# Attention with scores by rows and by columns in place of a turned P, and the sums turned in 32x32 blocks on VectorE

## The chip, the cores and the metric

One core of a Trainium2 chip runs the whole kernel. The metric is the device time of one execution in microseconds; the times shown are of several executions, and the profile is of one. The core's engines are TensorE (PE in the profile, its weight loads PEld), VectorE (DVE), ScalarE (ACT), GpSimd (POOL) and SyncE (SP); each works off its own queue in order, and they wait for one another at semaphores.

## What is computed

Four layers follow one another on x of 2 x 1024 tokens and 512 features, all in float32: a Mamba block, a feed-forward on half of the tokens, attention, and a mixture of experts. The change lies in the third, which is

```python
qkv = jnp.einsum('bsd,od->bso', x, w_project)
...
att = jnp.einsum('bhqd,bhkd->bhqk', q, k) / math.sqrt(HEAD_DIM)
causal = jnp.triu(jnp.ones((s, s), dtype=bool), k=1)
att = jnp.where(causal[None, None, :, :], jnp.float32(-1000000000.0), att)
att = jax.nn.softmax(att, axis=-1)
out = jnp.einsum('bhqk,bhkd->bhqd', att, v)
out = jnp.transpose(out, (0, 2, 1, 3)).reshape(b, s, d)
return jnp.einsum('bsd,od->bso', out, w_out)
```

with 16 heads of 32 features, 1024 positions in each of two batches, and the residual added outside.

## The kernel before

The kernel is a row of blocks, one function each, with a barrier between blocks and scratch tensors in memory: `project_in`, `selective_scan`, `mix_out`, `rank_tokens`, `select_ffn`, `attend_in`, `attend`, `attend_out`, `shared_ffn`, `route_tokens`, `experts`, `combine`. Inside a block each engine has its own program, and every wait is written out.

`attend_in` leaves q and k turned (features by tokens, each as a first fp32r part and a rest) in `s_q` and `s_k`, and v by tokens in `s_v`. `attend` (L1244) loops over four groups of four heads (`NHG`, `pe.Fori`), in each over the two batches, in each over eight tiles of 128 queries and four heads: 64 units a group. For a unit, TensorE makes the scores of 128 queries by up to 1024 keys (`score`, L1356; a product over 128 rows, which hold the four combinations of first part and rest). VectorE adds the mask, scales, and finds the least of the negated scores (`bound`, L1455). ScalarE takes the exponential and the row's sum (L1417). TensorE turns P in blocks of 128x128 (`turn`, L1369), VectorE and ScalarE copy the turned blocks out of PSUM (L1483, L1435). Once four heads are through, TensorE weighs v with the turned P, the four heads in four column groups of the array (`weigh`, L1382); ScalarE copies the turned output (L1423), TensorE turns it back (L1388), VectorE inverts four sums a row and multiplies (L1464, L1470). Two score buffers (`NS = 2`) and a lead of two units (`AHEAD`) set how far the engines run apart.

SP loads q, k (eight loads of 512 KB, each to 32 partitions and four heads) and v for a group and batch (`load`, L1306, L1308), and stores the output by tokens (`store`, L1314). Ahead of the loop it issues the loads of the first batch, the mask and the identity (L1318, L1319), then the loads of the second batch; behind it the weights of the next blocks (`late_weights`, L1327). GpSimd stores zeros into `s_xs` (31 stores of 512 KB, L1339), one behind the other from the block's start on.

`attend_out` (L1489) loads the output by tokens in chunks of 512 (`load_o`, L1517), turns it on TensorE (`turn`, L1555; four turns of 16 blocks, three of them in the middle of another chunk's products), splits it in a first part on ScalarE (L1579) and a rest on VectorE (L1601), multiplies it with `w_o` in three fp32r products per block (`exact_product`, L120), adds x, and normalises for the next block.

Of the kernel before, what the change touches and what calls it, by code (L numbers as in the profile page):

```python
# [6 lines left out]
F32R = mybir.dt.float32r  # L7
BF16 = mybir.dt.bfloat16
# [1235 lines left out]
def attend(nc, a, late_weights):  # L1244
# [4 lines left out]

    R, NS, AHEAD = 4, 2, 2
    UQ = HG
    UB = NQT * UQ
    U = B * UB
    LATE = NQT // 2 * UQ
    NORM = 4  # L1260
    NPT = 2 * HG
# [3 lines left out]
    with Scope(nc, "att") as s:  # L1265
        ident = s.sb("ident", [P, P])
        mask = s.sb("mask", [P, L])
        q = s.sb("q", [P, B, HG, L])
        kT = s.sb("kT", [P, B, HG, L])
        v_rows = s.sb("v_rows", [P, B, NQT, P])  # L1270
        sm = s.sb("sm", [P, R, L])
        low = s.sb("low", [P, R])
        p = s.sb("p", [P, R, L])
        pT = s.sb("pT", [P, NPT, NQT, P])
        total = s.sb("total", [P, NORM, HG])
        oT = s.sb("oT", [P, 2, P])
        rec = s.sb("rec", [P, 2, HG])
        o = s.sb("o", [P, B, NQT, HG, HD])
        zeros = s.sb("zeros", [P, Z_ROWS // P, D])
        ps_s = s.ps("ps_s", [P, NS, L])  # L1280
        ps_t = s.ps("ps_t", [P, 2, 4, P])
        ps_o = s.ps("ps_o", [P, 2, 512])
        oT_ok, o_full = (s.sem(n) for n in ("oT_ok", "o_full"))
        consts, s_full, low_ok, exp_ok, t0_full, t1_full, e0_ok, e1_ok, pv_ok, rec_ok, norm_ok, z_ok = (s.sem(n) for n in (
            "consts", "s_full", "low_ok", "exp_ok", "t0_full", "t1_full", "e0_ok", "e1_ok", "pv_ok", "rec_ok", "norm_ok", "z_ok"))
        w_in = s.sem("w_in")
        z_out = s.pool_dma_sem("z_out")
        g_in, o_out = s.sems("g_in", B), s.sems("o_out", B)
        block = s.block()
        G_LOADS = 2 * P // HD + 1  # L1290

        def unit(u):
            return u // UB, u % UB // UQ, u % UQ

        def late(i, u):

            return i * B * LATE + (u // UB) * LATE + (u % UB - LATE)

        @block.sync
        def _(sp):  # L1300
            def load(group, b):
                part = slice(b * L, (b + 1) * L)
                for n in range(P // HD):
                    r = slice(n * HD, (n + 1) * HD)
                    for dst, name, which in ((q, "s_q", n // 2), (kT, "s_k", n % 2)):
                        sp.dma_start(dst[r, b, :, :], a[name][bass.ds(group, 1), which, :, part].rearrange(  # L1306
                            "g (h d) t -> d (g h) t", d=HD)).then_inc(g_in[b], 16)
                sp.dma_start(v_rows[:, b, :, :],  # L1308
                             a["s_v"][part, bass.ds(group * P, P)].rearrange("(t p) n -> p t n", p=P)).then_inc(g_in[b], 16)

            def store(group, b):

                s.hold(sp, norm_ok, Z + (group * B + b + 1) * NQT + NORM)
                sp.dma_start(a["s_o"][b * L:(b + 1) * L, bass.ds(group * P, P)].rearrange("(t p) n -> p t n", p=P),  # L1314
                             o[:, b, :, :, :].rearrange("p t h d -> p t (h d)")).then_inc(o_out[b], 16)

            load(0, 0)
            sp.dma_start(mask[:, :], a["c_mask"]).then_inc(consts, 16)  # L1318
            sp.dma_start(ident[:, :], a["c_ident"]).then_inc(consts, 16)  # L1319
            load(0, 1)  # L1320
            with sp.Fori(0, NHG - 1) as i:
                for b in range(B):
                    store(i, b)
                    load(i + 1, b)

            for w, name in late_weights:
                sp.dma_start(w[:, :, :], a[name].rearrange("(k p) n -> p k n", p=P)).then_inc(w_in, 16)  # L1327
            for b in range(B):
                store(NHG - 1, b)
            for b in range(B):  # L1330
                sp.wait_ge(o_out[b], Z + NHG * 16)
            sp.wait_ge(w_in, Z + len(late_weights) * 16)

        @block.gpsimd
        def _(pool):
            nc.gpsimd.memset(zeros[:, :, :], 0.0).then_inc(z_ok, 1)
            pool.wait_ge(z_ok, Z + 1)
            with pool.Fori(0, N_TILES * SLOT_TILE // Z_ROWS) as i:
                nc.gpsimd.dma_start(rows(a["s_xs"], i * Z_ROWS, Z_ROWS), zeros[:, :, :]).then_inc(z_out, 16)  # L1339
            pool.wait_ge(z_out, N_TILES * SLOT_TILE // Z_ROWS * 16)  # L1340

        @block.tensor
        def _(pe):
            pe.wait_ge(consts, Z + 32)
            with pe.Fori(0, NHG) as i:

                def score(u):
                    b, t, h = unit(u)
                    if u % UB == 0:
                        pe.wait_ge(g_in[b], Z + (i + 1) * G_LOADS * 16)  # L1350

                    pe.wait_ge(low_ok, Z + i * U + u + 1)
                    keys = (t + 1) * P
                    for k in range(0, keys, 512):
                        n = min(512, keys - k)
                        last = nc.tensor.matmul(ps_s[:, u % NS, k:k + n], q[:, b, h, t * P:(t + 1) * P].bitcast(F32R),  # L1356
                                                kT[:, b, h, k:k + n].bitcast(F32R), start=True, stop=True)
                    last.then_inc(s_full, 1)

                def turn(u):  # L1360
                    b, t, h = unit(u)
                    pe.wait_ge(exp_ok, Z + i * U + u + R + 1)
                    for half in range(t // 4 + 1):
                        if half == 0:
                            pe.wait_ge(e0_ok, Z + i * U + u + R)
                        else:
                            pe.wait_ge(e1_ok, Z + late(i, u))
                        for k in range(4 * half, min(4 * half + 4, t + 1)):
                            last = nc.tensor.transpose(ps_t[:, half, k % 4, :], p[:, u % R, k * P:(k + 1) * P], ident[:, :])  # L1369
                        last.then_inc((t0_full, t1_full)[half], 1)  # L1370

                def weigh(n):
                    b, t = n // NQT, n % NQT

                    pe.wait_ge(norm_ok, Z + i * B * NQT + n + NORM - 1)
                    pe.wait_ge(e0_ok, Z + i * U + (n + 1) * UQ + R)
                    if t >= 4:
                        pe.wait_ge(e1_ok, Z + late(i, n * UQ) + UQ)
                    for k in range(t + 1):
                        for h in range(HG):  # L1380
                            c = slice(h * HD, (h + 1) * HD)
                            last = nc.tensor.matmul(ps_o[c, t % 2, 0:P], v_rows[:, b, k, c], pT[:, (n * UQ + h) % NPT, k, :],  # L1382
                                                    start=(k == 0), stop=(k == t))
                    last.then_inc(pv_ok, 1)
# [1056 lines left out]
```

## Time and profile before

| | us |
|---|---|
| median of 3 executions | 3154.43 (3152.57 to 3164.01) |
| the profiled execution | 3155.07 |
| its span | 3153.3 |
| attention, first to last instruction on the engines | 1979 to 2422 |
| projection behind it, first DMA to its last one | 2428 to 2503 |

The span is the time from the first to the last instruction of the profiled execution. A row names an engine, a line of the kernel, what it writes and reads, how often, and the busy time; a busy TensorE counts the whole length of a matmul, its tail included, so the distance between the starts of two matmuls in the timeline tells what one costs in a stream. The granted clock (PEclk) is a share of TensorE's 2.4 GHz; 0.50 is the lower level of 1.2 GHz.

### The profile page before, as it was taken

How to read it: one execution, taken by the hardware profiler on the slowest of the kernel's cores; microseconds unless marked ns; L12 is line 12 of the kernel's file. 1: busy time of each engine (PE TensorE's matmuls, PEld its weight loads, DVE VectorE, ACT ScalarE, POOL GpSimd, SP SyncE). 2: the span in 40 equal slices, each digit the busy share in tenths (PEclk: the TensorE clock that was granted, in tenths of full speed). 3: DMA queues.
4: the chain of work that ended last, by engine and by line, in shares of the span. 5: the costliest groups of instructions: out<-in, count | busy, mean ns of one | idle time of the engine just before them, and what ended most of it. 6: DMA issues, size and time to landing. Idle time of an engine off the chain costs nothing. (4 is left out here: it accounts for less than half of the span.)

```text
span 3153.3 us, 37163 instructions
## 1 busy us (share of the span) xinstructions
PE 2301.9 (73%) x11073; PEld 1429.5 (45%) x11073; DVE 1956.2 (62%) x2492; ACT 1082.4 (34%) x1724; POOL 963.3 (31%) x549
## 2 busy tenths in 40 slices
PE   7999566666666666673599495788887699259992
PEld 3444222222222222262455374555655577149991
DVE  4777599999999999866100341777876521324443
ACT  3545233333323323231111110556665121036661
POOL 1111276666666666402100202000000021233345
PEclk9999889989989989986799797889988889679996
DMA  3443577667567667265300447654542511367776
GB/s 138 155 157 145 182 227 220 203 192 231 175 193 216 190 211 225 99 218 218 121 27 10 151 177 268 238 108 91 108 127 80 197 62 41 127 220 284 279 267 247
DMA packets 252372, 537.89 MB, mean 171 GB/s; under 512 B 20564, under 2 KB 83300, under 8 KB 251588
## 3 DMA queue, kind: packets, MB, share of 16 engines
q1 hardware_dynamic: 240084, 494.68, 48.4%
q0 software_dynamic: 12144, 41.43, 3.4%
q8 instruction: 74, 1.21, 0.2%
q14 instruction: 70, 0.57, 0.1%
HBM read 376.46 MB, written 159.57 MB: 170 GB/s over the span
## 5 line engine op out<-in xcount | busy, mean ns | idle before, releaser
L596 POOL TENSOR_TENSOR scan_inp<-scan_du,scan_b_bc 128x1024 f32<-128x1024 f32 x256 | 601.1, 2352 | 373.8 <-DVE scan_h L611 311.9
L611 DVE TENSOR_TENSOR_SCAN scan_h<-scan_decay,scan_inp 128x1024 f32<-128x1024 f32 x256 | 582.1, 2279 | 36.4 <-POOL scan_inp L596 36.0
L673 PE MATMUL scan_ps_y<-scan_hc,scan_ident 128*128 128x512 f32 x1024 | 513.7, 626 | 76.2 <-DVE scan_y L623 76.2
L582 ACT ACTIVATE scan_decay<-scan_delta,scan_a_cur 128x1024 f32<-128x1024 f32 x256 | 286.2, 1118 | 639.8 <-DVE scan_h L611 639.7
L655 PE MATMUL scan_ps_c<-scan_cs,scan_sel 96*128 96x512 bf16 x512 | 160.5, 396 | 269.3 <-DVE scan_hc L635 236.7
L635 DVE TENSOR_TENSOR scan_hc<-scan_h,scan_ps_c 128x1024 f32<-128x1024 f32 x256 | 306.1, 1196 | 46.6 <-PE scan_ps_c L655 46.6
L673 PEld LDWEIGHTS scan_ps_y<-scan_hc,scan_ident 128*128 128x128 f32 x1024 | 203.3, 200 | 256.6 <-issue 137.3
L655 PEld LDWEIGHTS scan_ps_c<-scan_cs,scan_sel 96*128 96x128 bf16 x512 | 34.3, 100 | 478.0 <-DVE scan_hc L635 421.9
L1417 ACT ACTIVATE att_p<-att_sm,att_low 128x128 f32<-128x128 f32 (+7 forms) x256 | 199.2, 778 | 128.9 <-DVE att_low L1455 126.0
L1455 DVE CUSTOM_DVE_ANT_0 att_sm<-att_ps_s,att_mask 128x128 f32<-128x128 f32 (+7 forms) x256 | 192.3, 751 | 58.4 <-PE att_ps_s L1356 58.2
L1369 PE MATMUL att_ps_t<-att_ident,att_p 128*128 128x128 f32 x1152 | 191.3, 289 | 49.7 <-DVE att_pT L1483 35.7
L2230 DVE TENSOR_TENSOR moe_wgu_lo<-moe_wgu,moe_wgu_hi 128x1024 fp32r<-128x1024 f32 x62 | 73.2, 1222 | 209.0 <-ACT moe_wgu_hi L2155 209.0
L1483 DVE COPY att_pT<-att_ps_t 128x512 f32<-128x512 f32 (+3 forms) x256 | 150.8, 589 | 66.9 <-PE att_ps_t L1369 63.1
L1777 POOL TENSOR_TENSOR shr_xT_lo<-shr_xT,shr_xT_hi 128x512 fp32r<-128x512 f32 x16 | 20.5, 1314 | 550.0 <-ACT shr_xT_hi L1748 550.0
L1356 PE MATMUL att_ps_s<-att_kT,att_q 128*128 128x512 f32 (+3 forms) x384 | 142.9, 431 | 59.7 <-DMA att_ident<-in_c_ident 45.4
L1369 PEld LDWEIGHTS att_ps_t<-att_ident,att_p 128*128 128x128 f32 x1152 | 129.2, 144 | 117.0 <-issue 50.3
L273 PE MATMUL proj_ps_a<-proj_xnT,proj_w_in 128*128 128x512 f32 x320 | 142.6, 605 | 2.8 <-ACT proj_z L371 2.1
L273 PE MATMUL proj_ps_v<-proj_xnT,proj_w_in 128*128 128x512 f32 x288 | 129.2, 598 | 9.6 <-DVE proj_c_res L432 9.6
L2214 POOL TENSOR_TENSOR moe_wd_lo<-moe_wd,moe_wd_hi 128x1024 fp32r<-128x1024 f32 x31 | 74.4, 2400 | 199.0 <-ACT moe_wd_hi L2176 199.0
L1041 DVE TENSOR_TENSOR ffn_y<-ffn_ps_y,ffn_b 128x512 f32<-128x512 f32 x8 | 5.5, 691 | 201.0 <-PE ffn_ps_y L1008 201.0
L1008 PE MATMUL ffn_ps_y<-ffn_w,ffn_hT 128*128 128x512 f32 x256 | 110.4, 593 | 1.6 <-ACT ffn_hT L1026 1.6
L1356 PEld LDWEIGHTS att_ps_s<-att_kT,att_q 128*128 128x128 f32 x384 | 68.4, 206 | 91.3 <-issue 68.0
(286 smaller groups left out, 4467.6 us busy)
## 6 DMA issues: line engine op xcount, KB each, us to landing
scan_b_bc<-s_b SPq DMA_DIRECT2D x256, 512.0 KB, 10.6
att_q<-s_q SPq DMA_DIRECT2D x32, 512.0 KB, 13.2
att_kT<-s_k SPq DMA_DIRECT2D x32, 512.0 KB, 15.1
s_xs<-att_zeros POOLq DMA_DIRECT2D x31, 512.0 KB, 27.4
moe_xs<-s_xs SPq DMA_DIRECT2D x31, 512.0 KB, 5.6
moe_wgu<-in_wg SPq DMA_DIRECT2D x31, 512.0 KB, 4.3
moe_wgu<-in_wu SPq DMA_DIRECT2D x31, 512.0 KB, 5.1
moe_wd<-in_wd SPq DMA_DIRECT2D x31, 512.0 KB, 4.3
```

Source lines behind the costliest of these rows:

```text
L273: last = nc.tensor.matmul(dst, w_in[:, k, m * P:(m + 1) * P], xnT[:, ch, k, :], start=(k == 0), stop=(k == KD - 1))
L582: nc.scalar.activation(decay[:, n % RD, :], delta[:, b, :], ACT.Exp, scale=a_cur[:, b, n:n + 1]).then_inc(exp_ok, 1)
L596: nc.gpsimd.tensor_tensor(inp[:, n % R, :], du[:, b, :], b_bc[:, k, :], ALU.mult).then_inc(inp_ok, 1)
L611: nc.vector.tensor_tensor_scan(h[:, n % NH_, :], decay[:, n % RD, :], inp[:, n % R, :], 0.0, ALU.mult, ALU.add).then_inc(scan_ok, 1)
L635: nc.vector.tensor_tensor(hc[:, n % R, :], h[:, n % NH_, :], ps_c[:, :], ALU.mult).then_inc(hc_ok, 1)
L655: last = nc.tensor.matmul(ps_c[:, half * 512:half * 512 + 512], sel[:, n % 4, :], cs[:, b, n // 4, half * 512:half * 512 + 512], start=Tru ...
L673: last = nc.tensor.matmul(ps_y[:, half * 512:half * 512 + 512], ident[:, :], hc[:, n % R, half * 512:half * 512 + 512], start=(n == 0), st ...
L1356: last = nc.tensor.matmul(ps_s[:, u % NS, k:k + n], q[:, b, h, t * P:(t + 1) * P].bitcast(F32R), kT[:, b, h, k:k + n].bitcast(F32R), start ...
L1369: last = nc.tensor.transpose(ps_t[:, half, k % 4, :], p[:, u % R, k * P:(k + 1) * P], ident[:, :])
L1417: nc.scalar.activation(p[:, u % R, 0:keys], sm[:, u % R, 0:keys], ACT.Exp, bias=low[:, u % R:u % R + 1], scale=-1.0, accum_out=total[:, t ...
L1455: nc.vector.tensor_tensor_reduce(sm[:, u % R, 0:keys], ps_s[:, u % NS, 0:keys], mask[:, L - keys:L], -SCALE, HIGH, ALU.add, ALU.min, low[: ...
L1483: nc.vector.tensor_copy(pT[:, u % NPT, 0:n, :], ps_t[:, 0, 0:n, :]).then_inc(e0_ok, 1)
```

## The change

`attend` is written anew. The unit of work becomes a quad: four heads of one group `c` and one batch half `b`, eight in all. Scores are made twice. `tile` makes them by rows (queries on partitions) into two banks `ps_a`, and VectorE takes from each only the greatest (`largest`), with no write of the scores that is used later. `make_shift` turns the maxima into two rows of shifts per head (first part and rest, negative); TensorE turns them (`turn_rows`), ScalarE copies them (`read_rows`), SP writes them into rows 96 and 97 of q (`place_rows`), and k has ones there. `score` then makes the scores by columns (keys on partitions) over 98 rows, shift included, adds the mask on the diagonal by a bf16 product of mask and identity, and ScalarE's exponential is P turned already. `weigh` makes the weighted values and, with a matrix of ones, the sums, each 32 times; `normalise` turns the sums in 32x32 blocks on VectorE, inverts 16 columns, turns them back from a broadcast, and multiplies. The output leaves turned, so `s_o` holds features by tokens, and `attend_out` has no turns.

A quad has 48 jobs (12 steps of 128 keys by four heads, of 512 to 128 queries). The row scores of the next quad are spread over the jobs 7 to 47 of this one; its own last six come with jobs 0 to 5, its second half's shift with job 6, which is needed from job 16 on. Loads are 24 DMAs of 128 KB a quad, to 32 partitions each. The stores of zeros wait on normalising, three at a time. The late weights are loaded in the last quad.

```diff
+    NS, NA, NO = 2, 2, 2
+    STEPS = [(half, k) for half in range(NCH) for k in range(TT * (half + 1))]
+    JOBS = len(STEPS) * HG
+    TILES = [(h, t, 0) for h in range(HG) for t in range(TT)]
+    TILES += [(h, t, part) for h in range(HG) for t in range(TT, NQT) for part in range(2)]
+    N_LOW = HG * TT
+    TAIL = 6
...
+            def load(c, b):
                 part = slice(b * L, (b + 1) * L)
...
+                for h in range(HG):
+                    for dst, name, parts in ((q, "s_q", (0, 0, 1)), (kT, "s_k", (0, 1, 0))):
+                        for n, which in enumerate(parts):
+                            sp.dma_start(dst[n * HD:(n + 1) * HD, b, h, :],
+                                         a[name][bass.ds(c, 1), which, h * HD:(h + 1) * HD, part].rearrange("g d t -> (g d) t")).then_inc(qk_in[b][h], 16)
...
+            def place_rows(c, b, half):
+
+                s.hold(sp, rows_ok, Z + (c * B + b) * NCH + half + 1)
+                for h in range(HG):
+                    sp.dma_start(q[K_ROWS:K_ALL, b, h, half * CH:(half + 1) * CH],
+                                 shift_rows[2 * h:2 * h + 2, b, half, :]).then_inc(shift_in[b][half], 16)
...
+            def quad(c, b, before, after):
+                g = c * B + b
+                if after:
+
+                    s.hold(sp, s_full, Z + g * JOBS)
+                    load(*after)
+
+                    s.hold(sp, pv_ok, Z + g * len(STEPS) * 2)
+                    load_v(*after)
+                else:
+                    for w, name in late_weights:
+                        sp.dma_start(w[:, :, :], a[name].rearrange("(k p) n -> p k n", p=P)).then_inc(w_in, 16)
+                place_rows(c, b, 1)
+                if before:
+                    store(*before)
+                if after:
+                    place_rows(*after, 0)
...
+            with pool.Fori(0, N_Z // PER) as i:
+
+                s.hold(pool, norm_ok, Z + NO + i + 1)
+                for n in range(PER):
+                    nc.gpsimd.dma_start(rows(a["s_xs"], (i * PER + n) * Z_ROWS, Z_ROWS), zeros[:, :, :]).then_inc(z_out, 16)
...
+            def weigh(c, b, step, sums):
...
+                for h in range(HG):
+                    r = slice(h * HD, (h + 1) * HD)
+                    dst = (ps_l if sums else ps_o)[r, half, lo:hi]
+                    last = nc.tensor.matmul(dst, ones[:, :] if sums else v_rows[:, b, kb, r], p[:, step % 2, h, lo:hi],
+                                            start=(kb == 0), stop=(kb == (half + 1) * TT - 1))
+                last.then_inc(pv_ok, 1)
...
+            def quad(c, b, before, after):
+                for k in range(JOBS):
+                    step, h = k // HG, k % HG
+                    if k == 0:
+                        pe.wait_ge(shift_in[b][0], Z + (c + 1) * HG * 16)
+                    if k == TT * HG:
+                        pe.wait_ge(shift_in[b][1], Z + (c + 1) * HG * 16)
+                    score(c, b, k)
+                    if k < TAIL:
+                        tile(c, b, AHEAD + k)
+                    if k == TAIL:
+                        turn_rows(c, b, 1)
+                    if after:
+                        for j in tiles_ahead(k):
+                            if j == N_LOW:
+                                turn_rows(*after, 0)
+                            tile(*after, j)
+                    last = (c, b, step - 1) if step else before and (*before, len(STEPS) - 1)
+                    if last and h % 2:
+                        weigh(*last, h == 3)
...
+                nc.vector.transpose(sums[:, :], ps_l[:, half, :]).then_inc(turned_ok, 1)
+                dve.wait_ge(turned_ok, Z + g * NCH + half + 1)
+                nc.vector.reciprocal(inv[:, :], sums[:, :].rearrange("p (n r) -> p n r", r=HD)[:, :, 0]).then_inc(inv_ok, 1)
+                dve.wait_ge(inv_ok, Z + g * NCH + half + 1)
+                nc.vector.transpose(rec[:, :], inv[:, :].unsqueeze(2).to_broadcast([P, CH // HD, HD])).then_inc(rec_ok, 1)
+                dve.wait_ge(rec_ok, Z + g * NCH + half + 1)
+                dve.wait_ge(o_out[b], Z + c * 16)
+                nc.vector.tensor_tensor(oT[:, b, half * CH:(half + 1) * CH], ps_o[:, half, :], rec[:, :], ALU.mult).then_inc(norm_ok, 1)
```

In `attend_out`:

```diff
-            turn(0, 0, 1)
             pe.wait_ge(w_ok, Z + KD)
             def chunk(i, ch, more, more_2):
                 g = i * NCH + ch
-                pe.wait_ge(t_read, Z + (g + 1) * KD + NT)
+                pe.wait_ge(o_ok, Z + (g + 1) * KD)
                 for t in range(TT):
-                    if t == TURN_AT and more:
-                        turn(g + 1, 1 - ch, i + ch + 1)
```

## Rows read from the trace of the kernel before

**Rows 1.** Windows: length, busy us (count) by engine, granted clock, DMA share, GB/s

```profile
core 0: us, PE busy (x) PEld busy (x) DVE busy (x) ACT busy (x) POOL busy (x), PEclk, DMA share, GB/s
1979.00:2422.00 443.00, 374.75 (x3904) 261.28 (x3904) 348.31 (x895) 279.15 (x708) 0.00 (x0) 0.93 0.45 114
```

**Rows 2.** Waits in attention: who for whom, us in total, times, longest us

```profile
ACT att_p L1417 <- DVE att_low L1455: 126.0, 188, 1.8
...
PE att_ps_s L1356 <- DMA att_ident<-in_c_ident: 45.4, 1, 45.4
PE att_ps_t L1369 <- DVE att_pT L1483: 35.7, 111, 0.5
```

**Rows 3.** Groups by line and shape in attention: busy us, mean ns, idle before

```profile
L1483 DVE COPY att_pT<-att_ps_t 128x512 f32<-128x512 f32 x160 | 110.1, 688 | 34.0 <-PE att_ps_t L1369 33.0
...
L1455 DVE CUSTOM_DVE_ANT_0 att_sm<-att_ps_s,att_mask 128x512 f32<-128x512 f32 x32 | 21.8, 682 | 0.0
...
L1435 ACT COPY att_pT<-att_ps_t 128x512 f32<-128x512 f32 x32 | 18.5, 578 | 9.7 <-PE att_ps_t L1369 9.7
...
L1455 DVE CUSTOM_DVE_ANT_0 att_sm<-att_ps_s,att_mask 128x128 f32<-128x128 f32 x32 | 9.2, 289 | 58.4 <-PE att_ps_s L1356 58.2
```

**Rows 4.** Timeline, TensorE's pitches and one hand-over: start us, length us, instruction

```profile
2115.91 1.08 PE L1382 MATMUL att_ps_o<-att_pT,att_v_rows 128*32 128x128 f32 x32
...
2142.19 1.06 PE L1369 MATMUL att_ps_t<-att_ident,att_p 128*128 128x128 f32 x8 [0.38 <-DVE att_pT L1483]
...
2142.86 0.69 DVE L1483 COPY att_pT<-att_ps_t 128x512 f32<-128x512 f32 x1 [0.60 <-PE att_ps_t L1369]
...
2145.51 1.95 PE L1382 MATMUL att_ps_o<-att_pT,att_v_rows 128*32 128x128 f32 x64
...
2455.06 0.39 PE L120 MATMUL att_out_ps<-att_out_w_hi,att_out_oT_lo 128*128 128x512 f32 x1
...
2455.29 0.39 PE L120 MATMUL att_out_ps<-att_out_w_hi,att_out_oT_hi 128*128 128x512 f32 x1
```

**Rows 5.** Windows with loads under way, behind a loop's turn and at the start

```profile
1995.00:2000.00 5.00, 4.51 (x45) 2.93 (x44) 4.54 (x14) 3.05 (x8) 0.00 (x0) 1.00 1.03 410
...
2204.00:2208.00 4.00, 2.61 (x7) 1.52 (x7) 1.96 (x9) 2.66 (x11) 0.00 (x0) 0.50 1.01 206
...
2212.00:2216.00 4.00, 3.72 (x27) 2.23 (x25) 3.20 (x11) 2.23 (x7) 0.00 (x0) 0.50 1.04 214
```

**Rows 6.** DMA issues: KB, median us to landing; and SP's issues in the timeline

```profile
att_ident<-in_c_ident SPq DMA_DIRECT2D x1, 64.0 KB, 18.9
att_out_ident<-in_c_ident SPq DMA_DIRECT2D x1, 64.0 KB, 1.9
...
2042.82 0.60 SPq L1306 DMA_DIRECT2D att_q<-s_q  x1
...
2045.36 0.39 SPq L1308 DMA_DIRECT2D att_v_rows<-s_v  x1
```

**Rows 7.** Groups by line and shape elsewhere in the kernel; a fill from the timeline

```profile
L1923 DVE RECIPROCAL route_aff<-route_aff 128x256 f32<-128x256 f32 x1 | 1.8, 1753 | 0.0
...
L1976 DVE TENSOR_REDUCE route_ex_f<-route_cmp_t 128x31 f32<-128x496 f32 x1 | 0.7, 669 | 0.0
...
L1940 DVE RECIPROCAL route_wsum<-route_wsum 128x16 f32<-128x16 f32 x1 | 0.3, 253 | 0.0
...
1941.90 0.95 POOL L1336 MEMSET att_zeros<- 128x1024 f32 x1 [166.09 <-POOLq L93]
```

**Rows 8.** Groups by line in the projection: the turns, with TensorE's waits ahead of them

```profile
L1555 PE MATMUL att_out_ps_t<-att_out_ident,att_out_o 128*128 128x128 f32 x64 | 11.5, 334 | 18.0 <-DMA att_out_o<-s_o 12.5 <-DVE att_out_oT_lo L1601 5.6
```

**Rows 9.** Timeline of the projection's start: its first turn, its first products

```profile
2434.53 1.94 PE L1555 MATMUL att_out_ps_t<-att_out_ident,att_out_o 128*128 128x128 f32 x8 [12.48 <-DMA att_out_o<-s_o]
...
2440.39 0.80 PE L120 MATMUL att_out_ps<-att_out_w_hi,att_out_oT_hi 128*128 128x512 f32 x1 [1.40 <-DVE att_out_oT_lo L1601]
...
2443.86 0.40 PE L120 MATMUL att_out_ps<-att_out_w_hi,att_out_oT_lo 128*128 128x512 f32 x1
```

More of the change, by code:

```diff
@@ L1289, in attend, with span, over_quads @@
+        v_in, o_out = s.sems("v_in", B), s.sems("o_out", B)
+        shift_in = [s.sems(f"shift_in{b}_", NCH) for b in range(B)]
         block = s.block()
[L1290 to L1297, printed above, removed]
+        def span(step):
+            half, k = STEPS[step]
+            return max(0, k * P - half * CH), CH
+        def over_quads(eng, quad):
+            quad(0, 0, None, (0, 1))
+            with eng.Fori(0, NHG - 1) as c:
+                quad(c, 1, (c, 0), (c + 1, 0))
+                quad(c + 1, 0, (c, 1), (c + 1, 1))
+            quad(NHG - 1, 1, (NHG - 1, 0), None)
@@ L1299, in _, with tiles_ahead, ring @@
+        AHEAD = len(TILES) - TAIL
+        width = [CH - span(k // HG)[0] for k in range(JOBS)]
+        upto = lambda k: AHEAD * sum(width[TAIL + 1:k + 1]) // sum(width[TAIL + 1:])
+        def tiles_ahead(k):
+            return range(upto(k - 1), upto(k)) if k > TAIL else range(0)
+        def ring(j):
+            return j + (j >= N_LOW)
         @block.sync
         def _(sp):
-            def load(group, b):
+            def load(c, b):
                 part = slice(b * L, (b + 1) * L)
[L1303 to L1309, printed above, removed]
@@ L1342, in _ @@
+            for n in range(N_Z // PER * PER, N_Z):
+                nc.gpsimd.dma_start(rows(a["s_xs"], n * Z_ROWS, Z_ROWS), zeros[:, :, :]).then_inc(z_out, 16)
+            pool.wait_ge(z_out, N_Z * 16)
         @block.tensor
         def _(pe):
-            pe.wait_ge(consts, Z + 32)
[L1345 to L1384, printed above, removed]
-                def turn_back(n):
-                    pe.wait_ge(oT_ok, Z + i * B * NQT + n + 1)
-                    nc.tensor.transpose(ps_o[:, n % 2, P:2 * P], oT[:, n % 2, :], ident[:, :]).then_inc(o_full, 1)
-                for u in range(AHEAD + 1):
-                    score(u)
-                for u in range(U):
-                    if u + AHEAD + 1 < U:
-                        score(u + AHEAD + 1)
-                    turn(u)
-                    if u >= UQ and u % UQ == 0:
-                        weigh(u // UQ - 1)
-                    if u >= UQ and u % UQ == 3:
-                        turn_back(u // UQ - 1)
-                weigh(U // UQ - 1)
-                turn_back(U // UQ - 1)
@@ L1403, in _ @@
+            over_quads(pe, quad)
+            for sums in (False, True):
+                weigh(NHG - 1, 1, len(STEPS) - 1, sums)
         @block.scalar
         def _(act):
[L1405 to L1438 removed]
```

328 lines of the change are left out of this document (192 added, 136 removed).

## Prediction

> **What bounds the kernel now.** The change lies in the attention block and in the projection behind it, so I read the windows of that stretch first: attention runs for 443.0 us, with TensorE busy for 374.75, VectorE for 348.31 and ScalarE for 279.15 [rows 1]. No engine is full. The view of waits says why: ScalarE waits 126.0 us in 188 pieces for VectorE's minimum, and TensorE, whose instructions take little of its busy time at their true pitch, waits for VectorE's copies [rows 2]. It is a ring of hand-overs among three engines with two score buffers, and VectorE, at 79%, is the one to beat. One head group and one batch half (I call it a quad, there are eight) takes 443/8 = 55.4 us. Ahead of it 45.4 us pass before the first matmul [rows 2], because the mask and the identity wait behind nine loads and the stores of zeros.
>
> **Work per quad, before and after.** Pitches come from the timeline. An fp32r matmul follows another after 0.225 us at 512 columns, 0.44 ns a column; eight transposes of 128 columns take 1.06 us, of which about 0.29 is the tail, so 0.11 each; thirty-two more passes of the weighting (four heads, two passes each, four blocks of 128 keys) cost 1.95 - 1.08 = 0.87 us, so 0.218 us for a block of four heads [rows 4].
> TensorE before: scores 18,432 columns x 0.44 ns = 8.1; 144 transposes x 0.11 = 15.8; 36 blocks x 0.218 = 7.9; 8 transposes back 0.9: 32.7 us. After: scores by columns 8.1; scores by rows 8.1; 32 masks of 128 columns x 0.44 ns = 1.8 (no such product stands in the trace; the pitch is that of the fp32r ones, and it could be double); weighting and sums 2 x 7.9 = 15.7; eight small transposes 0.9: 34.6 us. TensorE gets no relief.
> VectorE before is 348.31/8 = 43.5. After: 48 maxima. Thirty-two are the masked kind, whose cost I take from the present one, 0.29 us at 128 columns and 0.68 at 512 [rows 3] and evenly in between, so 8 x (0.29 + 0.42 + 0.55 + 0.68) = 15.5; sixteen are plain reductions, 0.67 at 496 columns [rows 7], 0.69 at 512, so 11.0. Five short operations for the shifts, 0.2 each with their hand-over: 1.0. Twice the normalising: a 32x32 turn of 512 columns, which no row shows, so between a copy's 0.69 [rows 3] and twice that (some 15 us more in the whole, kept for the range), of which I take the copy's, whose form it shares; an inversion of 16 columns, 0.25 [rows 7]; the second turn 0.69; the product 0.69; with gaps 2.5 us, so 5.0. Sum 32.5. Inverting all 512 would cost 1.75 x 2 = 3.5 us more each time, as 256 columns take 1.75 [rows 7].
> ScalarE after: 48 exponentials without an accumulator, read from PSUM like the present copy (0.58 us at 512 columns [rows 3]), 22 us, and two small copies: 23.5. It bounds nothing while VectorE has maxima to find.
> So about 33 against 43.5 on the busiest engine; with no stall this would be worth 8 x 10 us. The order of the work takes most of it back.
>
> **One quad in time, from its first score.** (a) Jobs 0 to 6 carry the last six maxima, 3.8 us of VectorE, then the chain of the shift, then a turn on TensorE for which everything waits: 5.2 us. Weighting steps of 512, 384 and 256 columns and one normalising follow; by the pitches above job 16 is ready at 11 us.
> (b) Job 16 needs the second half's shift rows in q. SP places them in `place_rows(c,b,1)`, and in its queue that stands behind `load` of the next quad (24 DMAs of 128 KB) and `load_v`, which start only when the quad starts. One queue lands in order: the identity, issued behind loads, took 18.9 us, and 1.9 us on an idle queue [rows 6]. The present loads, to 32 partitions each as the new ones are, run at 206 to 214 GB/s with the DMA share at 1.0 [rows 5]. 3.15 MB at 206 is 15.3 us, v 0.52 MB 2.5, start and landing 2: the rows land at 20 us. SP's issues, 0.4 to 0.6 us each [rows 6], are done before. TensorE, ScalarE and VectorE stand for 9 us, in quads 1 to 6. In quad 0 the loads began during the lead-in, and in quad 7 only the 4 MB of late weights are ahead, on 128 partitions, so about 14.5 us there.
> (c) From job 16 on, the pair of 512-column jobs: score 0.23, first row score 0.39 to its end, hand-over 0.07 (the first four of eight transposes end at 2142.79, VectorE's copy of them starts at 2142.86 [rows 4]), maximum 0.60, hand-over 0.1, third row score 0.2, weighting 0.87: 2.46 us with three maxima, 1.7 with two; at 2.82 a pair 2.33. Two row-score banks can't cover the 0.87 of the weighting. Eight such pairs 18.6; the step before, bound by VectorE, 3.6 + 2.5 for a normalising; the other shift's turn and its copy on ScalarE 1.9; the last three steps 7.7. Sum 34.3.
> (d) After 9 us of rest the granted clock will be 0.5. The trace shows it back 3.5 us after the first matmul in one place (products of 0.80 us, later of 0.40 [rows 9]) and still at 0.50 after a loop's start with TensorE 65% and then 93% busy [rows 5]. Half clock costs 1.3 us per pair; I take 2.5 us per quad, between 1 and 14.
> So a quad is 20 + 34.3 + 2.5 = 57 us, no shorter than before's 55.4.
>
> **The whole.** Lead-in: the zero stores now wait on normalising (`s.hold(pool, norm_ok, ...)`), so they no longer ride with the first loads, and nobody waits for them before the block's end. Heads land every 3.8 us, the last at 1961.5; VectorE's fill of two rows, 8192 elements at the 0.93 ns of POOL's fill [rows 7], is 7.6 us and is hidden by the loads; 26 maxima at half clock and one turn follow: first score at 1983, against 1979 for the first matmul before. Quad 0: 45.3 + 1 = 46. Quads 1 to 6: 6 x 56.8 = 341. Quad 7 without row scores: 14.5 + four 512-steps of two pairs at 1.5 us (12) + step 4, 2.5, + the last three and the end, 7.1, + normalising 2.7 + clock 1 = 40. End at 1983 + 46 + 341 + 40 = 2410, against 2422.5: 12.5 us gained.
> Projection: o arrives turned, stored in runs of 4 KB and loaded in runs of 2 KB as x is, so the transfers stay. Three of the four turns stand in TensorE's stream: 48 transposes x 0.11 = 5.3, and 5.0 of the 5.6 us of waits for VectorE [rows 8]. The first turn, 2434.53 to 2440.39 [rows 9], becomes four casts and four differences of 0.69, 3.4 us, so 2.4 more: 12.5 less, with nothing behind it that would be late, as TensorE's products fill the rest.
> Sum: 25 us off a span of 3153.3 us; the execution took 3155.07, 0.6 above the median of 3154.43. Off that median: 3154.4 - 25 = 3129.
>
> **Rivals.**
> B, loads faster. The present loads alone move 206 GB/s, but DMA moved 410 while zeros went along [rows 5]; so the engines can do more when targets differ. The new loads go by turns to partitions 0-31, 32-63 and 64-95. If the last third fills beside the other two, 2.1 MB at 206 set the time, 10.2 us, and the rows land at 15: 3129 - 6 x 5 = 3099. Against it: the present loads change from the lower to the upper partitions too, and no window runs faster. 0.12. The page SBUF — State Buffer of the Trainium skill, section Door 1, has 0-31 and 32-63 on one half of the DMA's ports and 64-127 on the other; by that, B could be. Its section "Can I just issue two DMAs to hit both halves?" has two DMAs to the two halves at 6% over one, by which B would give no more than 3125; no run here shows that.
> C, slower: the clock. If TensorE stays at 1.2 GHz from job 16 to the quad's end, seven quads lose up to 14 us more, 12 taken: 3129 + 84 = 3213. It decides from 25/7 = 3.6 us per quad on. For it: 12 us and more at half clock behind a turn of the present loop, with TensorE up to 93% busy [rows 5]. Against: those were small matmuls, and the new stream is denser. 0.20.
> D, the packing of four heads fails at 512 columns: 4 x 0.87 = 3.5 us for a weighting, 18 x 2.6 = 47 us per quad, 3129 + 8 x 47 = 3505. The present passes of 128 columns take 0.027 us each, a quarter of a transpose's 0.11 [rows 4], so there it works. 0.03.
> E, hand-overs smoother than in (c), where VectorE alone sets the pace: its 37 maxima, shift and normalising are 25 us, at best 27 instead of 34.3: 3129 - 7 x 7 = 3080. 0.10.
> A, the forecast: 0.55, spread 3105 to 3155.
>
> **How the numbers follow.** The bound of what can be told from no change is 0.5%, 16 us. Faster: most of A, 0.37, with B and E 0.59. Same: 0.18, all but a little from A. Slower: 0.23, C, D and a remnant of A. Without the slow half of C, D and a part of E the range is 3075 to 3200; the likeliest case's own is 3105 to 3155.
>
> **What would show it.** In the new profile: TensorE's largest wait at the column scores, on the DMA of q from the shift rows, 9 us in each of six quads and none in the first; VectorE near 260 us in the stage; the weighting at 0.87 us per 512 columns; clock 0.5 behind each stall; the projection's stream without turns. Wrong if that wait is missing (then 3075), or if the half clock outlasts the first steps (then 3200 and over).

## Result and the profile after

The changed kernel takes 3167.18 us (median of 14 executions, 3159.72 to 3174.67) beside 3155.81 for the kernel before: ratio 1.0035, 95% interval 1.0027 to 1.0044. The forecast was 3129, faster; the time is in the range, the sign is not. The profiled execution took 3171.81 us, its span is 3170.1, 16.8 longer than before's 3153.3. Attention ends at 2457.5 instead of 2422.5, so it lost 35.0 us, and what lies behind it gained 18.2.

Windows of the kernel after, lead-in, quads 0, 1, 3, 6 and 7 and all from the first score on, columns as in [rows 1]:

```profile
core 0: us, PE busy (x) PEld busy (x) DVE busy (x) ACT busy (x) POOL busy (x), PEclk, DMA share, GB/s
1938.00:1985.00 47.00, 23.07 (x45) 11.85 (x45) 27.97 (x72) 2.35 (x4) 0.95 (x1) 0.50 0.62 164
1985.00:2040.40 55.40, 50.73 (x315) 22.84 (x314) 30.45 (x94) 23.29 (x50) 2.25 (x3) 0.92 0.08 30
2040.40:2105.20 64.80, 56.22 (x332) 24.84 (x328) 31.55 (x93) 23.43 (x50) 4.32 (x6) 0.82 0.36 115
...
2168.20:2236.40 68.20, 61.73 (x333) 26.51 (x329) 31.77 (x93) 23.72 (x50) 4.32 (x6) 0.75 0.34 108
...
2357.50:2416.50 59.00, 53.05 (x332) 23.38 (x328) 31.70 (x95) 23.21 (x50) 0.00 (x0) 0.88 0.48 143
2416.50:2460.00 43.50, 38.06 (x302) 15.41 (x298) 11.06 (x25) 21.91 (x49) 0.00 (x0) 0.97 0.07 25
...
1985.40:2457.50 472.10, 419.17 (x2579) 183.51 (x2579) 231.53 (x674) 185.21 (x399) 22.41 (x31) 0.86 0.31 99
```

VectorE's load did fall, from 348 us [rows 1] to 232 and 28 in the lead-in, 31.7 in a quad. TensorE's busy time rose by 44 us, and its clock fell from 0.93 to 0.86. The waits of TensorE in the scores and the groups of VectorE in attention, same kernel:

```profile
PE att_ps_s L1435 <- DMA att_q<-att_shift_rows: 22.9, 5, 6.6
PE att_ps_a L1415 <- DVE att_top L1540: 12.9, 17, 2.2
```

```profile
L1538 DVE TENSOR_REDUCE att_top<-att_ps_a 128x1 f32<-128x512 f32 x116 | 80.1, 691 | 67.1 <-PE att_ps_a L1415 58.6 <-issue 6.7
...
L1563 DVE STREAM_TRANSPOSE att_sums<-att_ps_l 128x512 f32<-128x512 f32 x16 | 11.4, 716 | 27.8 <-PE att_ps_l L1453 27.4
L1567 DVE STREAM_TRANSPOSE att_rec<-att_inv 128x512 f32<-128x512 f32 x16 | 11.4, 711 | 0.6
...
L1565 DVE RECIPROCAL att_inv<-att_sums 128x16 f32<-128x16 f32 x16 | 4.1, 253 | 0.5
```

The 32x32 turn, the one VectorE operation without a row before, costs 0.71 us, the lower end of what was allowed for it. The wait for the shift rows is there, in five of the quads 1 to 6. Around it in quad 1 and in quad 6, and at the projection's start, the timeline reads (SPq and POOL rows are issues):

```profile
2050.05 2.16 POOL L1389 DMA_DIRECT2D s_xs<-att_zeros  x3 [39.01 <-DVE att_oT L1570]
...
2054.87 2.85 SPq L1342 DMA_DIRECT2D att_q<-att_shift_rows  x4
...
2060.25 0.79 PE L1435 MATMUL att_ps_s<-att_q,att_kT 98*128 98x512 f32 x1 [5.87 <-DMA att_q<-att_shift_rows]
...
2369.55 2.43 SPq L1342 DMA_DIRECT2D att_q<-att_shift_rows  x4
...
2374.14 0.50 PE L1435 MATMUL att_ps_s<-att_q,att_kT 98*128 98x512 f32 x1 [2.58 <-DMA att_q<-att_shift_rows]
...
2471.11 0.79 PE L120 MATMUL att_out_ps<-att_out_w_hi,att_out_oT_hi 128*128 128x512 f32 x1 [16.18 <-DVE att_out_oT_lo L1693]
```

Quad 1 begins at 2040.36, so its job 16 starts at 19.9 us; its 512-column score is 0.79 us long, which is half clock. Quad 6 begins at 2357.56, no zero stores are left by then, and job 16 starts at 16.6, with a score of 0.50.

### The profile page after: what moved, and what is told of

The parts are those of the page before. It is cut to its first block and busy times, and to the rows that moved or that the text cites. A ratio compares the mean times of both kernels' runs of the same rounds, so it can differ in the third digit from the quotient of the medians.

```text
span 3170.1 us, 33390 instructions
## 1 busy us (share of the span) xinstructions
PE 2358.0 (74%) x9729; PEld 1353.9 (43%) x9729; DVE 1866.3 (59%) x2342; ACT 990.8 (31%) x1419; POOL 964.2 (30%) x549
## 5 line engine op out<-in xcount | busy, mean ns | idle before, releaser
L1514 ACT ACTIVATE att_p<-att_ps_s 128x512 f32<-128x512 f32 (+3 forms) x384 | 177.6, 489 | 299.6 <-PE att_ps_s L1438 155.6
L1415 PE MATMUL att_ps_a<-att_kT,att_q 96*128 96x512 f32 (+3 forms) x384 | 169.9, 466 | 53.0 <-DVE att_top L1540 17.1
L1540 DVE CUSTOM_DVE_ANT_0 att_junk<-att_ps_a,att_mask 128x128 f32<-128x128 f32 (+3 forms) x256 | 123.4, 488 | 145.1 <-PE att_ps_a L1415 142.8
L1435 PE MATMUL att_ps_s<-att_q,att_kT 98*128 98x512 f32 (+3 forms) x384 | 164.4, 450 | 23.0 <-DMA att_q<-att_shift_rows 22.9
L1435 PEld LDWEIGHTS att_ps_s<-att_q,att_kT 98*128 98x128 f32 x384 | 79.9, 210 | 162.2 <-ACT att_p L1514 78.1
L1538 DVE TENSOR_REDUCE att_top<-att_ps_a 128x1 f32<-128x512 f32 x128 | 88.5, 691 | 75.4 <-PE att_ps_a L1415 66.9
L1389 POOL DMA_DIRECT2D s_xs<-att_zeros x30 | 21.7, 735 | 351.3 <-DVE att_oT L1570 351.3
L1415 PEld LDWEIGHTS att_ps_a<-att_kT,att_q 96*128 96x128 f32 x384 | 88.4, 234 | 90.0 <-DVE att_top L1540 34.4
```

Of the source, the lines that this page charges most:

```text
L1415: nc.tensor.matmul(ps_a[:, ring(j) % NA, 0:n], q[0:K_ROWS, b, h, t * P:(t + 1) * P].bitcast(F32R), kT[0:K_ROWS, b, h, k:k + n].bitcast(F32 ...
L1435: last = nc.tensor.matmul(ps_s[:, k % NS, lo:hi], kT[:, b, h, kb * P:(kb + 1) * P].bitcast(F32R), q[:, b, h, half * CH + lo:half * CH + hi ...
L1514: nc.scalar.activation(p[:, step % 2, h, lo:hi], ps_s[:, k % NS, lo:hi], ACT.Exp, scale=SCALE).then_inc(exp_ok, 1)
L1540: nc.vector.tensor_tensor_reduce(junk[:, j % NA, 0:n], src, mask[:, CH - n:CH], 1.0, -HIGH, ALU.add, ALU.max, dst).then_inc(top_ok, 1)
```

## Experiments

Half clock means a granted clock of 0.5 in what follows, a gap is a stretch in which TensorE stands, and a turn of the loop is the step from one pass of its body to the next. Two theories stood at first. Q: the shift rows queue behind the loads, and the wait for them, with the half clock behind it, makes the quads long. O: TensorE's order does, as row tiles that wait for VectorE hold up what is behind them. Later came L (the turns of the loop cost time), G (every gap of TensorE of some 2 us costs itself and a half clock), and T against V (TensorE's own stream, or VectorE's chain, sets the quad). This table is put together from the timelines (starts of the scores) and the records of the clock; ratios are to the kernel before, run beside each.

```
                          quads 0 to 6 (us)                          half clock   median    ratio (95%)
                                                                     in 1-6 (us)
after                     55.0 64.9 62.9 68.2 64.2 56.9 59.0    119.5     3167.18   1.0035 (1.0027-1.0044)
e1 rows between           55.1 58.7 57.2 62.5 56.8 63.6 54.7     78.5     3152.99   0.9988 (0.9978-0.9998)
e2 weigh ahead            58.9 64.0 61.5 60.1 60.6 62.3 56.9     95.6     3169.93   1.0050 (1.0034-1.0067)
e4 invert all             60.8 64.2 65.4 61.8 64.6 61.8 61.2    109.2     3185.63   1.0100 (1.0071-1.0129)
e5 busy in wait           55.0 65.0 62.8 63.7 59.0 63.8 59.3     71.7     3169.75   1.0052 (1.0033-1.0070)
e6 no loop                55.0 63.1 65.5 62.3 61.2 67.7 60.4    119.5     3174.92   1.0055 (1.0038-1.0072)
e7 rows, no loop          54.9 55.1 53.8 58.5 53.8 54.6 56.1     41.0     3130.29   0.9911 (0.9895-0.9928)
e8 e7 + pieces            54.6 51.2 51.1 51.1 51.1 50.9 51.0      0.0     3103.05   0.9829 (0.9813-0.9845)
e9 e8 + weigh ahead       55.6 50.8 50.9 50.8 53.5 50.9 50.8      6.8     3104.75   0.9833 (0.9817-0.9850)
e10 e8, rows last         53.4 57.8 59.8 58.7 57.9 58.9 56.7     85.3     3143.04   0.9962 (0.9949-0.9976)
e11 e8, tiles twice       62.3 58.0 58.0 58.0 58.0 57.8 57.8      0.0     3160.48   1.0013 (1.0004-1.0023)
e12 e8, more VectorE      52.8 51.9 51.9 51.8 51.8 51.6 51.6      0.0     3111.35   0.9863 (0.9844-0.9882)
e13 e8, fewer sums        48.4 46.0 45.8 48.8 45.5 45.8 48.7     17.1     3072.31   0.9744 (0.9722-0.9766)
```

**e1, the shift rows between the loads of heads 1 and 2.**

```diff
-                    load(*after)
+                    load(*after, range(0, 2))
+                    place_rows(c, b, 1)
+                    load(*after, range(2, HG))
```

> SyncE issues the loads of heads 0 and 1 of the next quad, then places the shift rows of the second half, then loads heads 2 and 3; all else is as in the changed kernel. There TensorE waited 5.8, 6.6, 2.4, 5.3 and 2.6 us ahead of job 16 in five of the quads 1 to 6, and behind each of these waits the granted clock was at 0.5 for 3 to 31 us. Theory Q (queue and clock): these waits and the half clock that follows them are what made quads 1 to 4 and 6 take 59 to 68 us where quads 0 and 5 took 55 and 56.9. Then all six are near 56, the waits on the DMA of q from the shift rows fall from 38.8 us to under 8, and the time falls by about 40 us, to 3125 to 3135. Theory O (order on TensorE): the quads are long because row tiles that wait for VectorE hold up scores and weighting behind them; taking the wait for the rows away lets VectorE's ring take most of the time back, and 10 to 20 us are gained, to 3150 to 3160.

The wait for the rows is gone, and 14 us came of it: Q's direction, O's size. Two rows of waits, TensorE's and VectorE's, tell what was late next:

```profile
PE att_ps_a L1418 <- DMA att_kT<-s_k: 12.2, 5, 3.3
```

```profile
DVE att_top L1541 <- issue: 7.0, 2, 3.5
```

Row tiles now waited for the late heads, and VectorE stood 3.5 us at each of the two turns of the loop, where quads 3 and 5 took 13.1 us for their first eight jobs instead of 8.2.

**e2, the weighting ahead of the job's last row tile.**

```diff
-                    if after:
-                        for j in tiles_ahead(k):
...
+                    for j in ahead[:-1]:
...
                     if last and h % 2:
                         weigh(*last, h == 3)
+                    for j in ahead[-1:]:
...
```

> In each job in which TensorE weighs, the weighting stands ahead of the job's last row tile instead of behind all of them; nothing else is changed. In the changed kernel a pair of 512-column jobs takes 2.7 to 3.05 us, of which TensorE stands some 0.4 us at its third row tile for VectorE's maximum of the first, with 1.0 us of weighting queued behind that tile; VectorE in its turn runs dry while TensorE weighs. Theory O: this order is why the second part of a quad took 38.5 us at full clock where 34.3 were forecast; the pair falls to about 2.4 us, quads by 6 to 8 us, the time by about 50 us, to 3115 to 3130. Theory Q: job 16 still waits for rows that land 20 us behind the quad's start, so what is gained ahead of it turns into a longer wait and a longer half clock; only what lies behind job 16 gains, 2 to 3 us per quad, to 3145 to 3160.

No gain. A full step (two pairs, jobs 28 to 31) took 4.8 us instead of 5.05, but the shift's turn now stood behind a weighting (jobs 24 to 27: 7.5 to 10.9 us, 6.2 to 9.8 in the changed kernel). Both theories' numbers were missed, O's by more: TensorE's order alone was not what held the pairs.

**e4, the named part undone.**

```diff
-                nc.vector.transpose(sums[:, :], ps_l[:, half, :]).then_inc(turned_ok, 1)
...
-                nc.vector.reciprocal(inv[:, :], sums[:, :].rearrange("p (n r) -> p n r", r=HD)[:, :, 0]).then_inc(inv_ok, 1)
...
-                nc.vector.transpose(rec[:, :], inv[:, :].unsqueeze(2).to_broadcast([P, CH // HD, HD])).then_inc(rec_ok, 1)
+                nc.vector.reciprocal(rec[:, :], ps_l[:, half, :]).then_inc(rec_ok, 1)
```

> The part that the change is named for, undone alone: all 512 columns of the sums are inverted straight from PSUM, without the two 32x32 turns and with no inversion of 16. In the changed kernel the two turns take 0.71 us each and the inversion 0.25 us, 1.7 us in a normalising; before, an inversion of 256 columns took 1.75 us, so 512 should take about 3.5. So 16 normalisings are each 1.8 us longer on VectorE. If VectorE's chain sets the quads (both theories put the normalisings on TensorE's path, as it stood 2.1 us at one of them), the time rises by 16 x 1.8 = 29 us, to about 3200; if the normalisings lie under the wait for the shift rows, as half of them run ahead of job 16, by 10 to 15 us only, to 3183 to 3188.

The groups of VectorE, e4:

```profile
L1561 DVE RECIPROCAL att_rec<-att_ps_l 128x512 f32<-128x512 f32 x16 | 53.7, 3356 | 24.6 <-PE att_ps_l L1451 24.2
```

3.36 us against 0.71 + 0.25 + 0.71 = 1.67: 1.69 us more each, 27 in all, of which some 16 show, with the intervals give or take 10 (27.6 over its before against 11.4). That is the second number expected: part of the normalising lies under the waits. So inverting 16 columns is a gain inside a change that as a whole lost.

**e5, products for nobody in the wait.**

```diff
+                            for n in range(20):
+                                nc.tensor.matmul(ps_s[:, k % NS, :], kT[0:K_ROWS, b, 0, 0:P].bitcast(F32R),
+                                                 q[0:K_ROWS, b, 0, 0:CH].bitcast(F32R), start=True, stop=True)
                         pe.wait_ge(shift_in[b][1], Z + (c + 1) * HG * 16)
```

> In quads 1 to 6 TensorE computes 20 products of 512 columns that nobody reads (about 4.5 us at full clock) after the bank of job 16 is free and before it waits for the shift rows; nothing else is changed. If it is the rest in that wait that brings the clock to 0.5 (theory Q's second half), the clock stays at 1.0 through job 16 in the quads with waits over 4 us (1, 2 and 4), their quads fall from 65 to about 58 us, and the time falls by 10 to 25 us although work was added; in quads 3, 5 and 6, whose waits are 2.6 us or none, up to 4 us each are added. If the clock falls whatever TensorE does there, the time rises by 6 to 15 us, to 3178 to 3187.

Neither number: the time did not move. The half clock of quads 1 to 6 fell from 119.5 to 71.7 us, and quads 3 and 4 gained 4.5 and 5.2; but quads 1 and 2 still had gaps of 1.6 and 1.9 us behind the 20 products, and the clock fell there all the same, and quad 5, which had no wait, lost 6.9. That busy TensorE keeps its clock is thus seen in part only.

**e6 and e7, the loop written out; then the rows between heads 2 and 3 as well.**

```diff
-            with eng.Fori(0, NHG - 1) as c:
-                quad(c, 1, (c, 0), (c + 1, 0))
-                quad(c + 1, 0, (c, 1), (c + 1, 1))
+            for n, here in enumerate(quads):
+                quad(*here, quads[n - 1] if n else None, quads[n + 1] if n + 1 < len(quads) else None)
```

> The loop over the quads 1 to 6 (three turns of two quads) is written out on all engines; nothing else is changed. In the kernel with the rows between the heads, the first eight jobs took 13.1 us in the quads 3 and 5, which follow a turn of the loop, and 8.2 us in the others; at the turn VectorE stood 3.5 us with no wait that the profile shows, TensorE 2.0 us for it, and the granted clock was at 0.5 for 6.8 us behind. Theory L (the turn of the loop): written out, the first eight jobs take 8.2 us in all six. Here job 16 still waits for rows that land 20 us behind the quad's start, so that alone gains little: 0 to 6 us, 3166 to 3172. If instructions come as slowly in straight code, no quad gets shorter and the time stays or rises, 3171 to 3185.

The first eight jobs took 8.2 us in all six quads, as L had it, where the changed kernel took 11.5 and 12.7 behind its two turns. But nothing was gained in time, and 3175 lies above L's number: job 16 waited for its rows instead, and started at 20.0 us on the mean.

> The loop written out, and the shift rows of the second half placed between the loads of head 2 and of head 3 of the next quad. With the rows between heads 1 and 2 (3153) job 16 started at 13.9 us without a wait for its rows, but row tiles then waited 12.2 us in all for kT of a late head, and two quads paid 5 us each for the loop. Theory Q with L: job 16 at 13.9 us in all six quads, no wait for a late head, quads at 53 to 56 us, 3125 to 3135. Theory O: the ring on the row tiles sets the quad anyway, 3145 to 3153.

3130, as Q with L had it; job 16 starts at 13.9 us in four of the six quads and 14.2 on the mean, so this is the time it is ready at. In each quad one gap of 2.2 to 2.9 us is left, where the one piece of normalising holds VectorE. Timeline of TensorE and a window, e7:

```profile
2058.25 0.40 PE L1436 MATMUL att_ps_s<-att_q,att_kT 98*128 98x512 f32 x1
2060.85 0.30 PE L1416 MATMUL att_ps_a<-att_kT,att_q 96*128 96x128 f32 x1 [2.20 <-DVE att_top L1541]
2061.08 1.60 PE L1454 MATMUL att_ps_o<-att_p,att_v_rows 128*32 128x512 f32 x8
```

```profile
2062.00:2068.00 6.00, 6.00 (x21) 2.21 (x18) 1.98 (x8) 1.48 (x3) 1.14 (x2) 0.50 0.70 262
```

**e8, the normalising in four pieces**, one behind each of the next four maxima.

```diff
-                            normalise(*before, 1)
+                            due += pieces(*before, 1)
...
                             largest(*after, j)
+                            if due:
+                                due.pop(0)()
```

> As the kernel with the written-out loop and the rows between heads 2 and 3, and the four operations of each normalising (turn, inversion, turn back, product) no longer stand in one piece on VectorE, but one behind each of the next four maxima. In one piece they held TensorE up for 2.1 us in each quad, and the granted clock often fell to 0.5 behind it. Theory G (every gap of TensorE of about 2 us costs itself and the half clock behind it): seven quads gain 2 us and 2 to 4 us of half clock each, 28 to 40 us, to about 3095. Rival: the pieces only spread the same 1.9 us of VectorE's time over four maxima, TensorE waits as long in smaller parts, and the gain is under 10 us, 3118 or more.

27 us less than e7: G's case, at the edge of its 28 to 40. Windows of quads 2 and 6, e8:

```profile
2091.70:2142.80 51.10, 47.84 (x333) 21.48 (x329) 30.96 (x93) 23.32 (x50) 4.31 (x6) 1.00 0.47 145
...
2295.90:2346.90 51.00, 47.89 (x333) 21.48 (x329) 30.91 (x95) 23.32 (x50) 0.00 (x0) 1.00 0.54 166
```

No half clock from quad 1 to quad 6, and all quads alike. This kernel beats both, 1.7% under before.

**e9, e8 with the weighting ahead.** Edit as in e2.

> As the kernel with the normalising in pieces, and the weighting of a job ahead of its last row tile. Alone on the changed kernel this gave 0.25 us per pair of 512-column jobs, but took 3 us more where the shift's turn stands behind a normalising, and the time stayed the same. Theory O: with the normalising in pieces the second part of that is gone, and 7 quads gain 2 to 3 us each: 15 to 20 us less than the kernel with pieces, about 3080. If TensorE's own work fills the pairs (two scores, three tiles, one weighting of 1.0 us: 2.2 us of 2.5), the gain is under 8 us.

Nothing gained: O falls here too, and what TensorE does itself is left.

**e10, e8 with the rows behind all loads again.** Edit: `place_rows` behind `load` and `load_v`, as in the changed kernel.

> As the kernel with the normalising in pieces and the loop written out (3103 us, six quads at 51.1 us, no half clock between 1997 and 2389 us), but the shift rows of the second half stand behind all loads of the next quad again, as in the changed kernel. So the wait at job 16 alone is put back: rows at about 20 us instead of 13.9, 6 us in each of six quads, 36 us. What comes on top is what the half clock behind that wait costs. If it is what the prediction had, 2.5 us a quad, the time is 3103 + 36 + 15 = 3154; by what quads 1, 2 and 4 of the changed kernel showed (from job 16 on 42 to 45 us where 38.6 were needed at full clock), 4 to 6 us a quad, 3103 + 36 + 30 = 3169, so that the other two edits would have brought next to nothing without this one.

40 us lost, less than either number, since job 16 started at 16.7 us on the mean and not at 20. Per quad that is 2.8 us of later start (16.7 - 13.9) and 4.5 us behind it (41.6 from job 16 to the end, 37.1 in e8): what lies behind the wait, with 14 us of half clock a quad, cost 1.6 times the later start. Window of quad 2, e10:

```profile
2096.20:2156.00 59.80, 56.12 (x332) 24.69 (x328) 31.00 (x95) 23.73 (x50) 4.31 (x6) 0.83 0.41 124
```

**e11, e12, e13: which engine's work sets 51 us.** e11 writes the product of `tile` twice; e12 and e13:

```diff
...
+                    nc.vector.tensor_reduce(extra[:, n:n + 1], mask[:, :], AX.X, ALU.max)
```

```diff
+                if sums and kb:
+                    return
...
```

> As the kernel with the normalising in pieces (3103 us), but TensorE computes every row tile twice: 48 more products a quad with 18432 columns, about 8.1 us of TensorE's time a quad at 0.44 ns a column. Theory T: with the gaps gone TensorE's own stream sets the quad, back to back in the first 14 us and close to it behind; then seven quads gain 8 us each, 3155 to 3165. Theory V: VectorE's chain of maxima and pieces sets it, and TensorE has some 0.4 us free in each pair; then 10 to 20 us are added, under 3125.

> As the kernel with the normalising in pieces (3103 us), but VectorE does one more plain maximum over 512 columns of the mask, for nobody, behind each of the 16 plain maxima of a quad: 16 x 0.69 = 11 us, which takes it from 32 to 43 us of a quad's 51. Theory T: little is added, under 15 us in all, below 3118. Theory V: seven quads get 8 to 11 us longer each, 3160 to 3180.

> As the kernel with the normalising in pieces (3103 us), but the sums are weighed over the first 128 keys of each half only; the sums over the other blocks of keys are left out, so the output is divided by the wrong number. TensorE has 4608 - 1024 = 3584 columns fewer of weighting a quad, at 0.99 us per 512 some 6.9 us. Theory T: eight quads get 6 us shorter or more, until VectorE's chain is met: 3045 to 3060. Theory V: VectorE goes on as before, 3090 or more.

Windows of one quad in e11, e12 and e13, columns as in [rows 1], to be read beside e8's 51.10 us with TensorE busy for 47.84 and VectorE for 30.96:

```profile
2056.90:2114.90 58.00, 56.64 (x380) 28.18 (x376) 31.56 (x95) 23.66 (x50) 4.31 (x6) 1.00 0.41 128
...
2039.60:2091.50 51.90, 48.26 (x333) 21.62 (x329) 39.74 (x110) 23.35 (x50) 4.31 (x6) 1.00 0.46 143
...
2031.90:2077.90 46.00, 41.74 (x249) 20.32 (x249) 30.89 (x94) 23.60 (x50) 4.31 (x6) 1.00 0.49 161
```

8.8 us more of TensorE make a quad 6.9 longer, 57 us in all with the lead-in; 8.8 us more of VectorE (not the 11 expected) make it 0.7 longer, 8 in all. That is T. 6.1 us less of TensorE (not 6.9) make a quad 5.1 to 5.6 us shorter in four of the six, 31 in all and not the 43 to 58 expected. The time in which TensorE stands grew from 3.3 to 4.3 us a quad, in part because job 16 came early enough to wait for its rows again (0.9 us in the first two of these quads), and half clocks come back in two quads. That VectorE's chain was met, as the expectation had it, does not show: TensorE's waits for VectorE stayed as they were, 5.3 us in two quads for 5.6 in e8.

## Why the prediction was wrong

Its sum and what the timeline gives: lead-in to the first score 1983, measured 1985.4; quad 0 46, measured 55.0; quads 1 to 6 341, measured 376.2; quad 7 40, measured 40.9. Together 47.5 us more in attention. The projection was put at 12.5 us, and gave 18.2. So -25 became -25 + 47.5 - 5.7 = +16.8. In the prediction's own terms a quad from 1 to 6 was 20 + 34.3 + 2.5 = 56.8 us, and is 19.1 + 38.6 + 5.0 = 62.7 on the mean.

**The step that failed first is the work per quad, "TensorE gets no relief" at 34.6 us.** VectorE's 32.5 held (31.7). TensorE's stream was made of pitches of runs of like products [rows 4], and in the new stream unlike ones alternate. Timeline of TensorE in e8, at full clock:

```profile
2070.17 0.50 PE L1436 MATMUL att_ps_s<-att_q,att_kT 98*128 98x512 f32 x1
2070.51 0.40 PE L1416 MATMUL att_ps_a<-att_kT,att_q 96*128 96x512 f32 x1
2070.75 0.40 PE L1436 MATMUL att_ps_s<-att_q,att_kT 98*128 98x512 f32 x1
2070.99 0.40 PE L1416 MATMUL att_ps_a<-att_kT,att_q 96*128 96x512 f32 x1
2071.81 0.50 PE L1416 MATMUL att_ps_a<-att_kT,att_q 96*128 96x512 f32 x1 [0.42 <-DVE att_top L1539]
2072.24 1.06 PE L1454 MATMUL att_ps_o<-att_p,att_v_rows 128*32 128x512 f32 x8
2073.23 0.50 PE L1436 MATMUL att_ps_s<-att_q,att_kT 98*128 98x512 f32 x1
```

Score to tile to score is 0.24 us, as forecast. But the score behind a weighting takes 0.34, the tile ahead of one 0.43, and the weighting itself 0.99, not 0.87. From start to start over the quad at 2142.8 to 2193.9: weighting 18.8 us (15.7 forecast), column scores 13.4 (8.1), row tiles 15.4 (8.1), masks 2.9 (1.8), turns 0.7 (0.9); in 3.3 of these 51.1 us TensorE stood. Without them that is 47.8 us for 34.6, and e11 to e13 show that it sets the quad. ScalarE does not: in e8 it is busy for 23.3 us a quad and waits another 26 for TensorE's scores. The Trainium skill's page TensorEngine Tiling (Array Packing), section Key Properties, says that a change of the tiling mode drains TensorE; the weighting is packed in tiles of 32 columns and the scores are not, and 0.34 and 0.43 against 0.24 agree with it. No run tells the drain from other causes of the longer pitch, so that cause stays open; what the runs show is the price. Steps (a) and (c) built on the short pitches: without any wait for rows job 16 is ready at 13.9 us (e7, e8), not 11, and from there a quad needs 37.1 us at full clock (e8), not 34.3; in the changed kernel 38.6 (quad 0). The last three steps alone were 10.5 us in quad 0 for 7.7.

**(b) hit its number by luck, as two errors made up for each other.** Job 16 started at 19.1 us on the mean, for 20. The loads ran faster than the 206 GB/s assumed, and the three zero stores of a normalising, which (b) left out, rode along. Windows of the kernel after, quad 1 (two) and quad 6:

```profile
2045.00:2050.00 5.00, 4.71 (x38) 1.94 (x38) 4.35 (x13) 2.34 (x6) 0.00 (x0) 1.00 1.00 245
2050.00:2055.00 5.00, 4.38 (x43) 2.22 (x39) 1.67 (x8) 1.79 (x6) 2.16 (x3) 1.00 1.01 322
...
2367.50:2372.50 5.00, 4.06 (x39) 2.10 (x39) 1.56 (x6) 1.79 (x6) 0.00 (x0) 1.00 1.05 250
```

Without zeros job 16 starts at 16.6 (quad 6), and in e10, where in quad 1 they were issued 2.3 us behind the first of the rows and not ahead of them, at 16.7 on the mean. That the zeros alone make the difference was not tried by itself. The stall was 2.4 to 6.6 us in five quads, not 9 in six, because job 16 was ready later; so the part of rival B that says "faster loads" was true (250 GB/s in quad 6), and brought nothing like 30 us, as TensorE was not waiting that long.

**(d), the clock, was named at the right place and sized too small.** From job 16 on the six quads took 43.6 us on the mean, 5.0 over quad 0's 38.6, where 2.5 were put in; half clock lasted 119.5 us in them. Each fall came behind a gap of TensorE: 5.8, 6.6, 2.4, 5.3 and 2.6 us ahead of job 16, 1.9 at each turn of the loop. A gap of 2.2 us or more at a normalising had a fall behind it in six of e7's seven quads, not in quad 0; in quads 0 and 5 of the changed kernel such gaps (2.2 and 2.1) had none. So what decides it stays open. The forecast counted one gap per quad and left out the loop's turns and the normalising. Rival C had this mechanism, at up to 14 us a quad; 5 were enough for the slower side once 47.8 us of TensorE's own work stood in place of 34.6. The Trainium skill's page TensorE: Matmul & The Clock Gate, section HAM oscillation — how this bites in real kernels, tells of a kernel in which the wait for each tile's DMA put the array back to half clock every time; e10 beside e8 agrees, with half clock behind the wait in each of six quads, 2.8 us of later start and 4.5 us behind it.

**Right:** the transfers and the place of the wait, VectorE's relief, quad 7, the cost of the turn, and that the projection gains. Its size was 18.2 for 12.5: the first product stands 13.6 us behind attention's end instead of 17.9, so 4.3 for 2.4, and the rest, 13.9, came behind it, 12.6 of them in the projection's own products (45.5 us from the first to the end of the last, for 58.1). The forecast's own terms, 2.4 + 5.3 + 5.0, make 12.7 and not 12.5.

**Rival D** (the packing fails) is out: 0.99 us for four heads. **E** is out too, since TensorE and not VectorE sets the pace; e8 came to 3103 by another way, full clock.

## What to carry to other kernels

Add up the engine that gets more work by pitches taken between unlike neighbours, not from a run of like ones: a packed product between unpacked ones costs its own 0.99 us and another 0.3 for the two changes. Where TensorE is close to full, count its gaps as well as their length: here a start 2.8 us later cost another 4.5 behind it, at half clock, so a short transfer belongs ahead of bulk loads in its queue, and a long serial piece on another engine between the short ones that TensorE waits for.

## What the runs showed of the hardware that was not expected

VectorE stood 3.4 to 3.5 us at each of the two turns of the loop (the changed kernel, e1) without a wait that the profile shows; with the loop written out (e6, e7) it did not. SP's issues of the loads, 0.46 us apart in quad 6, stretched to 1 us and more when GpSimd's zero stores were issued beside them (quad 1, where the rows' issue began 14.5 us after the quad's start, 12.0 in quad 6). The stores are not all of it: in quad 1 of e10 three issues took 2.37 us for 1.35 with no store beside them. An inversion of 512 columns read from PSUM takes 3.36 us, 13 times that of 16 columns (0.25) and not 32 times.
